# Thirty-four instead of twenty-three feed-forward tiles woven into the gathers of a graph layer, on one core

## The chip, the core and the metric

One NeuronCore of a Trainium2 chip runs the whole kernel in one launch. The time is that of the device for one execution, in microseconds, and the kernel before has a median of 3245.24 us over three runs. TensorE is PE in the profile (its weight loads are PEld), VectorE DVE, ScalarE ACT, GpSimd POOL and SyncE SP. [...]

## The reference, cut to what matters

The layer takes 6250 nodes of 512 values and 100,000 edges, sorted by destination. Everything is float32.

```python
xn = _layernorm(x)
agg = segment_sum(xn[col], row)                    # 100,000 rows gathered and added
x = x + relu(xn @ self_w.T + self_b + agg @ neigh_w.T + neigh_b)  \
      + mix(xn)                                    # linear attention, then feed-forward
x = x + moe(_layernorm(x))                         # 8 experts, 2 chosen

# mix(x):
x = x + o @ Wo + bo                                # o: q scaled, times a small matrix
h = layernorm(x, g2, be2)
return x + gelu(h @ W1 + b1) @ W2 + b2
```

Since the product with `neigh_w` is linear, the kernel forms `y = xn @ neigh_w.T` first and gathers rows of `y`.

## The kernel before, in words

The nodes lie in 49 tiles of 128 rows. The kernel is a row of blocks. A block ends when all five engines have reached its end, and only then does the next begin. In order: stage A (edges sorted into places by tile, weights split in a high and a low part), a stage for q, k and v, a stage for the attention sums and for `y` and the self part, the **front stage** (lines 1274 to 1497), the **gather stage** (lines 1553 to 1817), a stage for the second norm and the router, and the experts.

Products are made of three: high times high, high times low, low times high (`split_products`, line 170). So each operand is transposed by TensorE into PSUM, copied by ScalarE (the high part) and subtracted by VectorE (the low part) before it is used.

**Scatters.** The sorted edges are written out by GpSimd, one column of 128 records an indirect DMA, 782 columns in all. `SCAT_A`, `SCAT_B` and `SCAT_C` are the numbers of turns of 17 columns in the first three stages. The rest goes in the front stage, in `SCAT_LAST` turns of `SCAT_E` columns: 34 turns of 4 (`scatter_step`, line 200; line 1328).

**The front stage.** Its loop runs over `FRONT` = 26 tiles as a software pipeline (`stages`, line 58): in turn t each engine does one step each of several tiles, in a fixed order. For a tile, VectorE scales q (`scaled_q`), TensorE transposes it and multiplies it with the attention matrix `wmix` (`attention`), VectorE adds the product to the input (`y_statistics`: Y, the statistics). GpSimd makes the inverse root of the variance (`root`, two instructions, between its scatters). VectorE normalizes (`normal`), TensorE transposes (`turn_u`) and multiplies with W1 (`first_products`), VectorE adds the bias (`bias`), ScalarE applies gelu, TensorE transposes (`turn_hidden`) and multiplies with W2 (`second_products`). `sum_up` puts input plus Y in one of two buffers XM, `mixed` adds the last product, SyncE stores XM. ScalarE's queue loads `agg`, the table of 49 tiles on which the gather stage adds, in seven loads at the start.

**The gather stage.** 834 gathers of 128 rows of `y` each are in 139 turns of six. GpSimd issues them one by one into twelve buffers: gather j of turn t waits for the product of gather j in turn t-2 (line 1601). For each, TensorE multiplies a one-hot matrix with the gathered rows into bank j of six (`spread`, line 1608), once VectorE has added that bank of the turn before. VectorE makes the next turn's one-hot matrices (`hot`, line 1695), and then adds the six banks to rows of `agg` (`add`, line 1708), each addition waiting for the one before.

The other `FUSED` = 23 tiles have their attention and feed-forward steps woven into this stage, one tile in `STEPS` = 6 turns. There is one buffer of each kind and one PSUM bank (PM) for all of a tile's products and transposes. The order is written out by hand: on TensorE in `tile` (line 1649), on VectorE in `tile` and `first_half` (lines 1794 to 1803), where `turn` puts one step behind the second addition and one behind the fourth.

```python
                def tile(m):
                    spread(m * STEPS, 0, lambda: turn_q(m))
                    attention(m)
                    spread(m * STEPS + 1, 1)
                    spread(m * STEPS + 2, 0)
                    turn_u(m)
                    spread(m * STEPS + 3, 1)
                    first_products(m)
```

The step given to `spread` stands between its third and fourth product.

## Time and profile before

| | us |
|---|---|
| median of three runs | 3245.24 |
| lowest, highest | 3242.31, 3249.57 |
| the profiled execution | 3247.74 |
| its span, first to last instruction | 3246.0 |
| DVE busy in the span | 2233.2 (69%) |
| PE busy | 2803.4 (86%) |
| POOL busy | 2175.1 (67%) |

Busy is the time inside instructions; waits and issue are not in it. The shares are means over stages with different limits, so they are read stage by stage. A row of a timeline has the start of an instruction in us from the span's start, its duration, engine, line, names and shape, and in square brackets how long the engine stood idle before it and what released it. Two rows' starts on one engine, subtracted, give what a step costs in its place, which can be less than its duration, since consecutive instructions overlap.

### The profile page before, as it was taken

How to read it: one execution, taken by the hardware profiler on the slowest of the kernel's cores; microseconds unless marked ns; L12 is line 12 of the kernel's file. 1: busy time of each engine (PE TensorE's matmuls, PEld its weight loads, DVE VectorE, ACT ScalarE, POOL GpSimd, SP SyncE). 2: the span in 40 equal slices, each digit the busy share in tenths (PEclk: the TensorE clock that was granted, in tenths of full speed). 3: DMA queues.
4: the chain of work that ended last, by engine and by line, in shares of the span. 5: the costliest groups of instructions: out<-in, count | busy, mean ns of one | idle time of the engine just before them, and what ended most of it. 6: DMA issues, size and time to landing. Idle time of an engine off the chain costs nothing. (4 is left out here: it accounts for less than half of the span.)

```text
span 3246.0 us, 44093 instructions
## 1 busy us (share of the span) xinstructions
PE 2803.4 (86%) x11444; PEld 1829.2 (56%) x11445; DVE 2233.2 (69%) x3546; ACT 683.6 (21%) x1191; POOL 2175.1 (67%) x2497
## 2 busy tenths in 40 slices
PE   4969999979968857988999999999998696799898
PEld 1538888836557736763433333343333594688687
DVE  9955555566576626867777777777777798566566
ACT  1003333301111102421001101010101363233333
POOL 0047777678888877757777777777777443566565
PEclk9879999989989978999999999999999656899999
DMA  3414444456656645437777777777777883577564
GB/s 105 126 52 150 153 154 152 137 192 224 208 179 218 238 137 173 133 105 233 227 224 232 232 229 226 226 231 229 229 225 208 223 297 104 175 265 247 164 207 150
DMA packets 283694, 618.40 MB, mean 191 GB/s; under 512 B 57670, under 2 KB 62799, under 8 KB 283624
## 3 DMA queue, kind: packets, MB, share of 16 engines
q0 software_dynamic: 120416, 316.67, 33.0%
q1 hardware_dynamic: 135656, 249.51, 22.7%
q10 hardware_dynamic: 27552, 51.39, 4.4%
q8 instruction: 31, 0.51, 0.1%
q14 instruction: 39, 0.32, 0.0%
HBM read 461.65 MB, written 161.39 MB: 192 GB/s over the span
## 5 line engine op out<-in xcount | busy, mean ns | idle before, releaser
L212 POOL DMA_INDIRECT rec_d<-rec,to x782 | 884.0, 1130 | 229.3 <-issue 223.9
L1602 POOL DMA_INDIRECT gathered<-y_d,table x834 | 808.0, 969 | 260.9 <-issue 149.7
L1615 PE MATMUL PA<-gathered,onehot 128*128 128x512 f32 x1668 | 828.0, 617 | 90.8 <-DMA gathered<-y_d,table 75.5
L1712 DVE TENSOR_TENSOR agg<-agg,PA 128x512 f32 x834 | 570.9, 685 | 255.6 <-PE PA L1615 188.6
L1615 PEld LDWEIGHTS PA<-gathered,onehot 128*128 128x128 f32 x1668 | 278.7, 189 | 549.8 <-DVE agg L1712 304.2
L2448 DVE TENSOR_TENSOR ZLm<-PTZm,ZHm 128x512 fp32r<-128x512 f32 x112 | 77.5, 692 | 153.5 <-ACT ZHm L2422 153.5
L206 POOL COPY to<-place_i 128x17 int32 (+3 forms) x72 | 17.7, 246 | 196.4 <-DVE place_i L607 172.1
L2337 POOL DMA_INDIRECT ZX<-zx_d,from_m x112 | 122.4, 1093 | 29.6 <-issue 21.8
L2377 PE MATMUL PHm<-e_hi,ZHm 128*128 x448 | 136.2, 304 | 3.4 <-DVE ZLm L2448 3.1
L1697 DVE TENSOR_TENSOR onehot<-PC,row_f 128x768 f32<-128x768 f32 x139 | 132.2, 951 | 0.0
L2377 PE MATMUL PHm<-e_hi,ZLm 128*128 x448 | 126.3, 282 | 0.0
L2377 PE MATMUL PHm<-e_lo,ZHm 128*128 x448 | 126.2, 282 | 0.0
L1881 POOL TENSOR_TENSOR XMp<-XMp,b_rows 128x512 f32<-128x512 f32 x49 | 63.3, 1294 | 79.2 <-DMA XMp<-xm_d 79.2
L1081 DVE TENSOR_REDUCE dots<-QA 128x56 f32<-128x3584 f32 x28 | 108.5, 3877 | 0.1
L1066 DVE TENSOR_TENSOR SOc<-PW,bias_self 128x512 f32<-128x512 f32 x49 | 33.7, 688 | 104.2 <-PE PW L177 104.2
L734 DVE SCALAR_TENSOR_TENSOR V<-PB_v,r_all,bias_all 128x512 f32<-128x512 f32 x49 | 36.8, 750 | 99.2 <-PE PB_v L177 99.2
L2395 PE MATMUL PYm<-e_hi,HHm 128*128 x224 | 97.2, 434 | 7.9 <-DVE HLm L2468 3.8
L2386 PE MATMUL PTZm<-ident,ZX 128*128 128x128 f32 x448 | 71.9, 284 | 37.0 <-DMA ZX<-zx_d,from_m 36.4
L729 DVE SCALAR_TENSOR_TENSOR KT<-PB_k,r_all,bias_all 128x512 f32<-128x512 f32 x49 | 36.8, 750 | 92.0 <-PE PB_k L177 92.0
L2416 ACT ACTIVATE HBm<-HBm,w_m 128x256 f32<-128x256 f32 x112 | 57.1, 510 | 202.2 <-DVE HBm L2442 202.2
L451 PE MATMUL ps_pos<-placed,ident 128*128 128x391 f32 x100 | 52.2, 660 | 49.4 <-DVE placed L530 49.4
L1002 ACT ACTIVATE XHc<-PTc 128x512 fp32r<-128x512 f32 x49 | 29.2, 596 | 299.2 <-PE PTc L929 299.1
(449 smaller groups left out, 6673.7 us busy)
## 6 DMA issues: line engine op xcount, KB each, us to landing
Qc<-q_d SPq DMA_DIRECT2D x14, 1792.0 KB, 16.8
Kc<-k_d SPq DMA_DIRECT2D x14, 1792.0 KB, 10.7
gathered<-y_d,table POOLq DMA_INDIRECT x834, 3.8
xn_d<-XN SPq DMA_DIRECT2D x49, 256.0 KB
q_d<-Q SPq DMA_DIRECT2D x49, 256.0 KB, 2.0
k_d<-K SPq DMA_DIRECT2D x49, 256.0 KB
v_d<-V SPq DMA_DIRECT2D x49, 256.0 KB, 2.1
XNc<-xn_d ACTq DMA_DIRECT2D x49, 256.0 KB, 5.9
```

Of the source, the lines that this page charges most:

```text
L212: e.indirect_dma_start(dest, bass.IndirectOffsetOnAxis(to[s][0:rows, j:j + 1], 0), rec[s][0:rows, 2 * j:2 * j + 2], None).then_inc(scat.se ...
L1081: e.tensor_reduce(dots[s][:, :, i * H:(i + 1) * H], heads(QA), AX.X, ALU.add)\
L1602: e.indirect_dma_start(gathered[t % 2][j][:, :], None, y_d, bass.IndirectOffsetOnAxis(table[:, GRP * t + j, 0:1], 0))\
L1615: e.matmul(PA[j][:, :], onehot[s][:, j, :], gathered[s][j][:, :], start=True, stop=True)\
L1697: e.tensor_tensor(onehot[s][:, :, :], PC[:, :].unsqueeze(1).broadcast_to([P, GRP, P]), row_f[:, bass.ds(GRP * t, GRP)].unsqueeze(2).broadc ...
L1712: e.tensor_tensor(rows, rows, PA[j][:, :], ALU.add).then_inc(f_add.sem, 1)
L1881: e.tensor_tensor(XM[s][:, :], XM[s][:, :], b2_rows[:, :], ALU.add).then_inc(f_xb.sem, 1)
L2337: e.indirect_dma_start(ZX[s][:, :], None, table, bass.IndirectOffsetOnAxis(from_m[:, s:s + 1], 0))\
L2377: mm = e.matmul(PH[s % 2][:, 0:HID], a[:, s % 2, c, :], b[:, bass.ds(n, 1), c, :].rearrange("p e n -> p (e n)"), start=(c == 0 and i == 0) ...
L2386: mm = e.transpose(PTZ[s % 2][:, c, :], ZX[s][:, c * P:(c + 1) * P], ident[:, :])
L2395: mm = e.matmul(PY[s % 2][:, :], a[:, s % 2, m, :], b[:, bass.ds(n, 1), m, :].rearrange("p e n -> p (e n)"), start=(m == 0 and i == 0), st ...
L2448: e.tensor_tensor(ZL[:, s % 2, :, :], PTZ[s % 2][:, :, :], ZH[:, s % 2, :, :].bitcast(F32), ALU.subtract).then_inc(f_zl.sem, 1)
```

## The change

`FUSED` goes from 23 to 34 and `STEPS` from 6 to 4, so the front stage has 15 tiles, and the woven tiles take 136 of the 139 turns, four each. A woven turn has up to two steps behind its second addition and up to two behind its fifth. On TensorE the transposes of u and of the hidden rows stand in the middle of a `spread`. In the front stage the inverse root is a square root on ScalarE (`deviation`) and a reciprocal on VectorE (`root`), as the woven tiles have it already, and XM has four buffers, the two new ones in memory that is free there. The first 21 tiles of `agg` are loaded in three loads at the start, the other 28 two a turn. The scatters are redistributed: two turns of 17 in stage A instead of one, and 17 turns of 7 in the front stage instead of 34 of 4.

```diff
-        SCAT_A, SCAT_B, SCAT_C = 1, 18, 19
-        SCAT_E, SCAT_LAST = 4, 34
-        FUSED = 23
+        SCAT_A, SCAT_B, SCAT_C = 2, 18, 19
+        SCAT_E, SCAT_LAST = 7, 17
+        FUSED = 34
         FRONT = TILES - FUSED
-        STEPS = 6
+        STEPS = 4
...
-        XM = Es.two("XMe", [P, D])
+        XMS = 4
+        XM = [*Es.two("XMe", [P, D]), qsum, ksum]
...
-        AGG_LOADS = 7
+        AGG_FIRST, AGG_SIZE, AGG_LOADS = 3, 7, 2
+        AGG_REST = TILES - AGG_FIRST * AGG_SIZE
...
-                def root(t, s):
-                    e.wait_ge(f_mv.sem, f_mv.after(t))
-                    e.wait_ge(f_u.sem, f_u.freed(t))
-                    e.wait_ge(f_rs.sem, f_rs.after(t - 1))
-                    e.tensor_tensor(sc[:, :], mv[s][:, 1:2], eps_c, ALU.add).then_inc(f_rs.sem, 1)
-                    e.wait_ge(f_rs.sem, f_rs.after(t, 1))
-                    e.tensor_tensor(rs[s][:, :], sc[:, :], mhalf, ALU.pow).then_inc(f_rs.sem, 1)
...
-                stages(e, SCAT_LAST, (0, scatter), (-EARLY_TURNS, root_of_front))
+                stages(e, SCAT_LAST, (0, scatter))
...
+                def deviation(t, s):
+                    e.wait_ge(f_mv.sem, f_mv.after(t))
+                    e.wait_ge(f_rs.sem, f_rs.freed(t))
+                    e.activation(sc[s][:, :], mv[s][:, 1:2], ACT.Sqrt, bias=eps_c).then_inc(f_dev.sem, 1)
+
+                def load_agg(t, s):
+                    if not (isinstance(t, int) and t >= AGG_REST // AGG_LOADS):
+                        for i in range(AGG_LOADS):
+                            u = AGG_FIRST * AGG_SIZE + AGG_LOADS * t + i
+                            e.dma_start(agg[:, bass.ds(u * D, D)], tile_rows(self_d, u)).then_inc(s_agg, 16)
+
+                stages(e, FRONT, (1, high_u), (2, deviation), (3, load_agg), (1, gelu), (4, high_q), (1, high_hidden))
...
+                def root(t, s):
+                    e.wait_ge(f_dev.sem, f_dev.after(t))
+                    e.wait_ge(f_u.sem, f_u.freed(t))
+                    e.reciprocal(rs[s][:, :], sc[s][:, :]).then_inc(f_rs.sem, 1)
...
                     spread(m * STEPS, 0, lambda: turn_q(m))
                     attention(m)
                     spread(m * STEPS + 1, 1)
-                    spread(m * STEPS + 2, 0)
-                    turn_u(m)
-                    spread(m * STEPS + 3, 1)
+                    spread(m * STEPS + 2, 0, lambda: turn_u(m))
                     first_products(m)
-                    spread(m * STEPS + 4, 0)
-                    turn_hidden(m)
-                    spread(m * STEPS + 5, 1)
+                    spread(m * STEPS + 3, 1, lambda: turn_hidden(m))
                     second_products(m)
...
-                def turn(t, s, after_two=None, after_four=None, ahead=True):
+                def turn(t, s, after_two=(), after_five=(), ahead=True):
...
-                        if j == 1 and after_two:
-                            after_two()
-                        if j == 3 and after_four:
-                            after_four()
-
-                def first_half(m):
-                    turn(m * STEPS + 1, 1, lambda: y_of(m), lambda: y_statistics(m))
-                    turn(m * STEPS + 2, 0, lambda: sum_up(m), lambda: normal(m))
-                    turn(m * STEPS + 3, 1, lambda: low_u(m))
-
-                def tile(m):
-                    first_half(m)
-                    turn(m * STEPS + 4, 0, lambda: bias(m), lambda: scaled_q(m + 1))
-                    turn(m * STEPS + 5, 1, lambda: low_hidden(m), lambda: xn_with_bias(m + 1))
-                    turn(m * STEPS + 6, 0, lambda: mixed(m), lambda: low_q(m + 1))
+                        for step in {1: after_two, 4: after_five}.get(j, ()):
+                            step()
+
+                def tile(m, last=False):
+                    turn(m * STEPS + 1, 1, [lambda: y_of(m)], [lambda: y_statistics(m)])
+                    turn(m * STEPS + 2, 0, [lambda: normal(m)], [lambda: low_u(m), lambda: sum_up(m)])
...
+                        turn(m * STEPS + 3, 1, [lambda: bias(m), lambda: scaled_q(m + 1)],
+                             [lambda: low_hidden(m), lambda: xn_with_bias(m + 1)])
+                        turn(m * STEPS + 4, 0, [lambda: mixed(m)], [lambda: low_q(m + 1)])
```

Three places in the built program. First VectorE at the end of a woven tile, in the turn that holds `mixed` and `low_q` (L1712 and L1719 are `add`, place by place; rows of registers are left out). Before:

```order
L1712 TENSOR_TENSOR agg<-agg,PA 128x512
L1781 TENSOR_TENSOR records<-PM,records 128x512
L1712 TENSOR_TENSOR agg<-agg,PA 128x512
L1712 TENSOR_TENSOR agg<-agg,PA 128x512
L1726 TENSOR_TENSOR AL<-PM,AH 128x512
L1712 TENSOR_TENSOR agg<-agg,PA 128x512
L1712 TENSOR_TENSOR agg<-agg,PA 128x512
```

Now:

```order
L1719 TENSOR_TENSOR agg<-agg,PA 128x512
L1788 TENSOR_TENSOR records<-PM,records 128x512
L1719 TENSOR_TENSOR agg<-agg,PA 128x512
L1719 TENSOR_TENSOR agg<-agg,PA 128x512
L1719 TENSOR_TENSOR agg<-agg,PA 128x512
L1733 TENSOR_TENSOR AL<-PM,AH 128x512
L1719 TENSOR_TENSOR agg<-agg,PA 128x512
```

The low part of q (AL) has moved behind the fifth addition, and one addition is left behind it in the turn.

Second TensorE around the transposes of u (ksum, into PM), in the turn that holds `normal`. Before:

```order
L1615 MATMUL PA<-gathered_2,onehot 128x512
L1615 MATMUL PA<-gathered_3,onehot 128x512
L1615 MATMUL PA<-gathered_4,onehot 128x512
L1615 MATMUL PA<-gathered_5,onehot 128x512
L1632 MATMUL PM<-ident,ksum 128x128 x4
L1615 MATMUL PA<-gathered_0,onehot 128x512
```

Now:

```order
L1626 MATMUL PA<-gathered_2,onehot 128x512
L1643 MATMUL PM<-ident,ksum 128x128 x4
L1626 MATMUL PA<-gathered_3,onehot 128x512
L1626 MATMUL PA<-gathered_4,onehot 128x512
L1626 MATMUL PA<-gathered_5,onehot 128x512
L177 MATMUL PM<-w_hi,AH 128x256
```

Three gathers' products of the same turn now stand behind the transposes, and the first products follow within the turn.

Third GpSimd in the front stage, one turn of its loop. Before:

```order
L206 COPY to<-place_i 128x4
L207 COPY rec<-records 128x8
L210 TENSOR_TENSOR pace<-zeros 128x1
L212 DMA rec_d<-rec,to 107008x2 x4
L1320 TENSOR_TENSOR sc_e<-mv_e,consts 128x1
L1322 TENSOR_TENSOR rs_e<-sc_e,consts 128x1
```

Now:

```order
L206 COPY to<-place_i 128x7
L207 COPY rec<-records 128x14
L210 TENSOR_TENSOR pace<-zeros 128x1
L212 DMA rec_d<-rec,to 107008x2 x7
```

The two instructions of the root are gone, and a turn has seven scatters.

## Rows read from the trace of the kernel before

**Rows 1.** Stages: from:to, length, busy us (count) by engine, granted clock, DMA share, GB/s
```profile
1190.00:1457.00 267.00, 207.63 (x1056) 160.89 (x1056) 173.56 (x352) 80.47 (x133) 187.59 (x290) 0.89 0.48 155
1465.60:2545.00 1079.40, 972.34 (x2588) 413.63 (x2588) 821.15 (x1296) 111.68 (x161) 807.37 (x834) 1.00 0.77 224
```
**Rows 2.** Front stage, VectorE: the Y line (durations ns, first and last start), timeline row
```profile
L1469 DVE TENSOR_TENSOR Ye<-PO,XNe x26: 691/692/693, 1237.2 to 1438.0; 128x512 f32<-128x512 f32 x26
1421.07 0.69 DVE L1490 TENSOR_TENSOR XMe<-Xe,Ye 128x512 f32<-128x512 f32 x1 [1.24 <-DMA xm_d<-XMe]
```
**Rows 3.** GpSimd: timeline rows, and the scatters' group of 1264 to 1430
```profile
201.04 0.97 POOL L212 DMA_INDIRECT rec_d<-rec,to  x1 [0.30 <-issue]
222.41 0.20 POOL L206 COPY to<-place_i 128x17 int32<-128x17 int32 x1 [20.40 <-POOLq L377]
1194.72 1.00 POOL L212 DMA_INDIRECT rec_d<-rec,to  x1 [0.27 <-issue]
...
L212 POOL DMA_INDIRECT rec_d<-rec,to x85 | 88.0, 1036 | 24.4 <-issue 24.1 <-DVE mv_e L1474 0.3
```
**Rows 4.** Gather stage, 1470 to 2500: GpSimd's group (busy, mean ns, idle before)
```profile
L1602 POOL DMA_INDIRECT gathered<-y_d,table x809 | 783.6, 969 | 246.6 <-issue 144.2 <-PE PA L1615 102.4
```
**Rows 5.** Gather stage: VectorE's timeline from the turn with mixed on
```profile
2021.21 0.69 DVE L1712 TENSOR_TENSOR agg<-agg,PA 128x512 f32 x1 [0.70 <-PE PA L1615]
...
2022.73 0.68 DVE L1781 TENSOR_TENSOR records<-PM,records 128x512 f32<-128x512 f32 x1
...
2025.14 0.69 DVE L1712 TENSOR_TENSOR agg<-agg,PA 128x512 f32 x1 [1.12 <-PE PA L1615]
2025.74 0.68 DVE L1726 TENSOR_TENSOR AL<-PM,AH 128x512 fp32r<-128x512 f32 x1
...
2030.55 0.69 DVE L1712 TENSOR_TENSOR agg<-agg,PA 128x512 f32 x1 [1.73 <-PE PA L1615]
2031.46 0.69 DVE L1712 TENSOR_TENSOR agg<-agg,PA 128x512 f32 x1 [0.23 <-PE PA L1615]
2032.07 0.68 DVE L1746 TENSOR_TENSOR qsum<-PM,records 128x512 f32<-128x512 f32 x1
...
2033.58 0.69 DVE L1712 TENSOR_TENSOR agg<-agg,PA 128x512 f32 x1 [0.23 <-DVE agg L1712]
...
2035.11 0.69 DVE L1712 TENSOR_TENSOR agg<-agg,PA 128x512 f32 x1
...
2036.63 0.95 DVE L1697 TENSOR_TENSOR onehot<-PC,row_f 128x768 f32<-128x768 f32 x1
2037.50 0.68 DVE L1712 TENSOR_TENSOR agg<-agg,PA 128x512 f32 x1
```
**Rows 6.** Gather stage: VectorE and TensorE around normal and the u transposes
```profile
1995.08 0.15 DVE L1764 RECIPROCAL rs_f<-sc_f 128x1 f32<-128x1 f32 x1
1995.27 0.70 DVE L1770 TENSOR_SCALAR ksum<-qsum,mv_f,rs_f 128x512 f32<-128x512 f32 x1
...
1996.52 1.02 PE L1615 MATMUL PA<-gathered,onehot 128*128 128x512 f32 x2
```
**Rows 7.** Gather stage: TensorE's timeline in first and second products, q transposes
```profile
2003.63 0.28 PE L177 MATMUL PM<-w_lo,AH 128*128 128x256 f32 x1
...
2004.92 1.45 PE L1615 MATMUL PA<-gathered,onehot 128*128 128x512 f32 x3
...
2018.88 0.40 PE L177 MATMUL PM<-w_lo,HHf 128*128 128x512 f32 x1
...
2020.04 2.74 PE L1615 MATMUL PA<-gathered,onehot 128*128 128x512 f32 x6
2023.47 0.66 PE L1622 MATMUL PM<-ident,place_i 128*128 128x128 f32 x4 [0.69 <-DVE records L1781]
```
**Rows 8.** Gather stage: VectorE's bias and ScalarE's gelu
```profile
2007.62 0.41 DVE L1776 TENSOR_TENSOR place_i<-PM,b_rows 128x256 f32<-128x256 f32 x1
2008.07 0.42 ACT L1679 ACTIVATE place_i<-place_i 128x256 f32<-128x256 f32 x1 [9.44 <-DVE place_i L1776]
```

More of the change, by code:

```diff
@@ L1304, in store @@
                     e.dma_start(tile_rows(xm_d, t), XM[s][:, :]).then_inc(xm_out.sems[s], 16)
-                stages(e, FRONT, (6, load_qs), (4, load_xn), (3, load_x), (0, store))
-                for s in range(2):
-                    e.wait_ge(xm_out.sems[s], xm_out.after(FRONT - 1 - s, (FRONT - 1 - s) % 2))
-                e.wait_ge(s_agg, 16 * AGG_LOADS)
+                stages(e, FRONT, (6, by_two(load_qs)), (4, by_two(load_xn)), (3, by_two(load_x)), (0, store), period=XMS)
+                for t in range(FRONT - XMS, FRONT):
+                    e.wait_ge(xm_out.sems[t % XMS], xm_out.after(t, t % XMS))
+                e.wait_ge(s_agg, 16 * (AGG_FIRST + AGG_REST))
             @block.gpsimd
@@ L1385, in _ @@
             def _(e):
-                for i in range(AGG_LOADS):
-                    n = TILES // AGG_LOADS
+                for i in range(AGG_FIRST):
+                    n = AGG_SIZE
                     e.dma_start(agg[:, i * n * D:(i + 1) * n * D].rearrange("p (t d) -> p t d", d=D),
@@ L1495, in mixed @@
                     e.tensor_tensor(XM[s][:, :], PF[:, :], XM[s][:, :], ALU.add).then_inc(f_xm.sem, 1)
-                stages(e, FRONT, (1, low_u), (1, sum_up), (3, xn_with_bias), (3, y_statistics), (1, bias), (5, scaled_q),
-                       (2, normal), (4, low_q), (0, mixed), (1, low_hidden))
+                stages(e, FRONT, (1, by_two(low_u)), (1, sum_up), (3, by_two(xn_with_bias)), (3, by_two(y_statistics)),
+                       (1, by_two(bias)), (5, by_two(scaled_q)), (2, by_two(root)), (2, by_two(normal)),
+                       (4, by_two(low_q)), (0, mixed), (1, by_two(low_hidden)), period=XMS)
         Es.close()
@@ L1788, in turn @@
                         add(t, j, values[j])
-                        if j == 1 and after_two:
-                            after_two()
-                        if j == 3 and after_four:
-                            after_four()
-                def first_half(m):
-                    turn(m * STEPS + 1, 1, lambda: y_of(m), lambda: y_statistics(m))
-                    turn(m * STEPS + 2, 0, lambda: sum_up(m), lambda: normal(m))
-                    turn(m * STEPS + 3, 1, lambda: low_u(m))
-                def tile(m):
-                    first_half(m)
-                    turn(m * STEPS + 4, 0, lambda: bias(m), lambda: scaled_q(m + 1))
-                    turn(m * STEPS + 5, 1, lambda: low_hidden(m), lambda: xn_with_bias(m + 1))
-                    turn(m * STEPS + 6, 0, lambda: mixed(m), lambda: low_q(m + 1))
+                        for step in {1: after_two, 4: after_five}.get(j, ()):
[3 more added lines that the diff above has]
+                    turn(m * STEPS + 2, 0, [lambda: normal(m)], [lambda: low_u(m), lambda: sum_up(m)])
+                    if last:
+                        turn(m * STEPS + 3, 1, [lambda: bias(m)], [lambda: low_hidden(m)])
+                        turn(m * STEPS + 4, 0, [lambda: mixed(m)], ahead=m * STEPS + 5 < turns)
+                    else:
+                        turn(m * STEPS + 3, 1, [lambda: bias(m), lambda: scaled_q(m + 1)],
+                             [lambda: low_hidden(m), lambda: xn_with_bias(m + 1)])
+                        turn(m * STEPS + 4, 0, [lambda: mixed(m)], [lambda: low_q(m + 1)])
                 hot(0, 0)
@@ L1807, in _ @@
                 xn_with_bias(0)
-                turn(0, 0, None, lambda: low_q(0))
+                turn(0, 0, (), [lambda: low_q(0)])
                 with e.Fori(0, FUSED - 1, 1) as m:
                     tile(m)
-                last = FUSED - 1
-                first_half(last)
-                turn(last * STEPS + 4, 0, lambda: bias(last))
-                turn(last * STEPS + 5, 1, lambda: low_hidden(last))
-                turn(last * STEPS + 6, 0, lambda: mixed(last), ahead=last * STEPS + 7 < turns)
-                for t in range(last * STEPS + 7, turns):
+                tile(FUSED - 1, last=True)
+                for t in range(FUSED * STEPS + 1, turns):
                     turn(t, t % 2, ahead=t + 1 < turns)
```

25 lines of the change are left out of this document (12 added, 13 removed).

## Prediction

> **What bounds the kernel now.** I read four views: the table by stage, the instruction groups of GpSimd, the timelines of VectorE and TensorE inside one woven tile, and the front stage's own rows.
>
> The table [rows 1] gives two stages that the change resizes. The front stage (26 tiles of attention and feed-forward) takes 267.0 us, 1190 to 1457, and the gather stage, with 23 more tiles woven in, runs from its first one-hot at 1465.6 to the last addition, which ends at 2544.2: 1078.6 us. In the gather stage look at the shares: PE 972 of 1079 busy, DVE 821, POOL 807. None is full, so the groups must tell. In 1470 to 2500, POOL issued 809 gathers, busy 783.6 us and idle 246.6, and the idle time is the issue gap of about 0.30 us behind each one [rows 4]: 1030.2 / 809 = 1.273 us a gather, 7.64 a turn of six, 45.8 a tile of six turns. GpSimd sets the pace. What matters next is how close the chain of VectorE and TensorE is to the same pace.
>
> The front stage is different: between its first and last Y row [rows 2] lie 200.8 us for 25 tiles, 8.03 each, and each time VectorE stands 1.24 us before the XM row, released by the store of XM [rows 2].
>
> **The front stage: 11 tiles go, and GpSimd becomes its end.** The inverse root leaves GpSimd: two instructions a tile. ScalarE gets a square root with its table, VectorE a reciprocal of 0.15 to 0.19 us [rows 6]. Four XM buffers take away the 1.24 us. Per tile 8.03 - 1.24 + 0.19 = 7.0; I take 7.1, since the attention product needs QL and Y needs the product, a loop that leaves VectorE little more room. The first Y is at 1237.2, so the 15th would be at 1237.2 + 14 x 7.1 = 1336.6. The way from the last Y to the end, 1438.0 to 1457.0, is 19: tile work ends at 1356, or some 5 earlier if the thinner agg loads (three blocks of seven tiles ahead, the other 28 tiles two a turn) let the weights through sooner. ScalarE's new work, a root and two 256 KB loads a tile, I cost at nothing: VectorE's seven microseconds hide it.
>
> GpSimd, though, now has 17 turns of 7 scatters, 119 instead of 136, and nothing else. In the busy part of the stage one took 1.036 plus 0.287 of gap (88.0 and 24.4 us over 85) [rows 3], and a turn adds its copies, about 0.45. From the first scatter at 1194.7 [rows 3]: 119 x 1.323 + 16 x 0.45 = 164.6, to 1359.3; then landing, the last wait and the drain. I take 3.8 for these, what GpSimd needed in the first stage after its last scatter's start at 201.0, with no root in between. So the front ends near 1363, not 1457: **-93.5 us**. GpSimd, not the tiles, is what ends last. Bounds: 1.27 per scatter (the gap in the quiet stage [rows 3]: 0.97 + 0.30) gives -100; all at 1.45 gives -79.
>
> The Trainium skill, "SBUF — State Buffer", section "Who interferes with whom", says that VectorE with two SBUF inputs and GpSimd reading SBUF lock each other out for a whole instruction, not in shares. Were each scatter held by one 0.69 us row, the front would end about 80 later and the sum 80 higher; the 1.036 of rows 3, beside 0.97 when VectorE rests, says that a scatter loses 0.07 on average, so the measured value stays.
>
> **Stage A: one more turn of 17 scatters.** GpSimd stood 20.40 us before the next stage [rows 3]. Seventeen scatters at 1.30 plus 0.45 are 22.5, and the finish takes 3.8 after the last start: from 201.0 to 227.3, against the stage's end at 222.2. **+5 us**, between +3 and +7.
>
> **The gather stage: 34 tiles of four turns.** The sum of busy time says that it fits. GpSimd needs 24 x 1.273 = 30.6 us for four turns, VectorE's instructions some 29, TensorE's some 28. But the order of each engine is fixed, TensorE may be at most one turn (six banks) ahead, and the tile has five places where one waits for the other. I lay one tile out, in turns A (y, statistics), B (normal, low_u, sum_up), C (bias, low_hidden), D (mixed, low_q), from the start of one low_q to that of the next. No gather is late in it.
>
> The lengths, all on VectorE [rows 5] unless said: addition to addition 0.91 (2030.55 to 2031.46); an addition to another row, the one-hot too, or a feed-forward row to the next addition, 0.60 to 0.61; statistics in between 1.53 (2033.58 to 2035.11); one-hot to addition 0.87 (2036.63 to 2037.50). low_q to the first addition of the next turn, with the attention product on TensorE in between, 4.81 (2025.74 to 2030.55). mixed to the fourth addition of its turn, with the q transposes in between, 2.41 (2022.73 to 2025.14). A gather's product start to the addition that reads it, 1.17 (2020.04 to 2021.21) [rows 5, 7]. normal to the product behind the u transposes 1.25 (1995.27 to 1996.52) [rows 6]. First products 12 x 0.117 = 1.41, second 6 x 0.232 = 1.39 [rows 7].
>
> 1. low_q to normal: 4.81 + 0.91 + 0.61 + 0.60 + 0.92 + 0.91 + 1.53 + 0.61 + 0.87 + 0.91 + 0.61 + 0.19 = 13.48. The additions no longer hide the attention product, because low_q stands behind the fifth addition now and only one is left.
> 2. The u transposes stand in the middle of turn B, behind its third product, and wait for normal, which VectorE does behind its second addition. Before, they stood behind all six. To the fourth addition 1.25 + 1.17 = 2.42.
> 3. To low_u 1.52. To the first addition of C, through low_u (0.68), its signal (0.05), first products and product: 3.31. To bias 1.52.
> 4. The hidden transposes stand in the middle of C: bias to gelu 0.45, gelu 0.42 [rows 8], then, chosen from the u transposes (0.5 for four), 0.08 of signal and 0.30 for two, and the product 1.17: 2.42. To low_hidden 1.52.
> 5. To D's first addition, through low_hidden 0.42, 0.05, second products 1.39, 1.17: 3.03. To mixed 1.52, to the fourth addition 2.41, to low_q 1.52.
>
> Together 34.67 us, against 30.6 of GpSimd. The same lengths in the old order give 44.8 for six turns, just under GpSimd's 45.8: two turns fewer save about 12 of plain additions, and 2 come back as waits. So the bound moves from GpSimd to the waits between VectorE and TensorE; GpSimd will wait for a free buffer instead.
>
> The stage: 11.7 to the first A (its one-hot, as now), 33 x 34.67 = 1144.1, the last tile 33, two bare turns 14: 1202.8 against 1078.6. **+124 us.** My uncertainty of a tile is 0.5 us, so 17 us of the whole. Everything behind this stage, and the second and third stage, has the same instructions.
>
> **Sum.** +5 - 93.5 + 124 = +35.5. The profiled execution took 3247.74 us (span 3246.0 and 1.74 around it), so 3283; it stood 2.5 above the median of 3245.24, so the median becomes **3281 us**. About 0.2%, 6.5 us, is what a measurement of this kernel can tell from no change.
>
> **Rivals.**
> - *GpSimd keeps the pace (the other side).* If the buffers (twelve gathers, six banks) hid every wait, four turns would take 30.6 and the stage its 1078.6: -93.5 + 5, median **3157 us**. For it: all busy sums fit. Against: rows 5 show VectorE standing 1.7 us for TensorE even with two spare turns. It decides below 30.6 us a tile; the total breaks even at 33.6. Chance 0.08.
> - *Half of the waits hide*, TensorE being further ahead than I laid it: 32.6 us a tile, 33 x 2.07 = 68 less, **3213 us**. Against: four of the five waits are for a row of the same turn, which no lead helps. Chance 0.06.
> - *The clock falls.* TensorE will stand 2.8 us before the u transposes of each tile (third product done 11.4, normal done 14.2). The clock's two levels are 1.2 and 2.4 GHz. The gather stage had a granted 1.00 throughout, with stands of 0.69 us before the q transposes [rows 1, 7]; the front stage, with longer ones, a mean of 0.89 [rows 1]. If every attention product ran at half of the clock, 12 x 0.232 = 2.8 us more, 34 tiles, +95: **3376 us**. Against: the share of busy TensorE stays near 80%. The Trainium skill, "TensorE: Matmul & The Clock Gate", section "HAM oscillation — how this bites in real kernels", says that bursts with waits in between re-throttle again and again. Chance 0.06.
> - *My forecast*, 0.80; its own range is 3258 to 3304.
>
> **How the numbers follow.** The forecast's lower tail reaches 3246 with a tile of 33.8 and a front 6 us shorter; 3308 is a tile of 35.2 and a front 10 us longer. Range 3246 to 3308: it leaves out the two faster cases (0.14) and the clock with the upper tail. Faster by over 0.2%: 0.14; within: 0.05, the forecast's lower edge; slower: 0.81.
>
> **What would show it.** Gather stage about 1203 us; low_q to low_q 34.7; VectorE's wait before the addition behind the attention product 2.2 us longer than its additions; TensorE standing near 2.8 us before the u transposes; GpSimd's gathers 1.44 apart, idle on TensorE's products. In the front, no wait before XM, a Y every 7.1, and GpSimd's last scatter near 1359 + 5. I am wrong if gathers keep 1.27, or if the granted clock in the stage is below 1.00.

## The result and the profile after

The changed kernel takes **3324.05 us** (median of 4 executions, 3321.83 to 3330.22), the kernel before 3245.71 beside it: ratio 1.024 [1.0227, 1.0252]. The sign was forecast, the size was not: +78 us, where the sum said +35.5 and the range ended at 3308.

First the table by stage, in the form of [rows 1]; the last two rows are two stretches of equal length inside the gather stage.

```profile
1201.60:1373.40 171.80, 121.42 (x616) 95.82 (x616) 103.97 (x224) 79.52 (x116) 130.90 (x170) 0.85 0.54 174
1382.00:2620.00 1238.00, 1041.60 (x3028) 511.77 (x3028) 882.10 (x1449) 165.03 (x238) 799.11 (x834) 0.96 0.70 205
1815.00:1950.00 135.00, 112.50 (x342) 55.81 (x341) 98.49 (x163) 19.03 (x27) 88.11 (x94) 0.99 0.71 211
1960.00:2095.00 135.00, 113.94 (x331) 56.40 (x330) 95.54 (x159) 18.15 (x27) 86.49 (x91) 0.95 0.69 207
```

The granted clock of the gather stage is 0.96 and was 1.00. It isn't spread evenly: where it is 0.99 GpSimd issues 94 gathers in 135 us, where it is 0.95 only 91. Set out against the steps of the prediction, in microseconds of the two profiled executions:

| stretch | before | after | difference | predicted |
|---|---|---|---|---|
| start to the second stage's first copy | 222.4 | 234.0 | +11.6 | +5 |
| from there to the first one-hot of the gather stage | 1243.2 | 1148.0 | -95.2 | -93.5 |
| gather stage, first one-hot to the last addition's end | 1078.6 | 1237.7 | +159.1 | +124.2 |
| rest | 701.8 | 704.1 | +2.3 | 0 |

So two terms are off: 34.9 us in the gather stage and 6.6 us in stage A. The groups of the gather stage, 1385 to 2600 (busy, mean ns, idle before and its releasers), answer to [rows 4]:

```profile
L1613 POOL DMA_INDIRECT gathered<-y_d,table x827 | 793.0, 959 | 421.9 <-PE PA L1626 252.1 <-issue 169.8
L1719 DVE TENSOR_TENSOR agg<-agg,PA 128x512 f32 x819 | 560.1, 684 | 344.7 <-PE PA L1626 319.9 <-DVE agg L1719 23.7
L1643 PE MATMUL PM<-ident,ksum 128*128 128x128 f32 x136 | 27.8, 338 | 85.4 <-DVE ksum L1777 85.4
```

GpSimd no longer sets the pace: it waits 252.1 us for products to free its buffers. VectorE stands 319.9 us before additions, and TensorE 85.4 us before the transposes of U, 2.5 us a tile (four transposes each). The start of each one-hot gives the length of every turn. In most tiles A takes 9.71 us, B 8.9 to 9.8, C 8.54, D 8.25; six tiles, three of them in the stretch of 1815 to 1950, have a B of 8.16. With that B the sum is 34.65; the prediction's was 34.67. Four rows of VectorE in such a tile: low_q, the addition behind the attention product, normal and the next low_q.

```profile
1856.28 0.68 DVE L1733 TENSOR_TENSOR AL<-PM,AH 128x512 fp32r<-128x512 f32 x1
...
1861.10 0.69 DVE L1719 TENSOR_TENSOR agg<-agg,PA 128x512 f32 x1 [2.67 <-PE PA L1626]
...
1869.76 0.55 DVE L1777 TENSOR_SCALAR ksum<-qsum,mv_f,rs_f 128x512 f32<-128x512 f32 x1
...
1890.92 0.68 DVE L1733 TENSOR_TENSOR AL<-PM,AH 128x512 fp32r<-128x512 f32 x1
```

All of the excess is in turn B of the other tiles. TensorE's timeline in one of them (start, duration, line, tiles, number of instructions, idle before):

```profile
2006.55 2.31 PE L1626 MATMUL PA<-gathered,onehot 128*128 128x512 f32 x5
2011.40 0.66 PE L1643 MATMUL PM<-ident,ksum 128*128 128x128 f32 x4 [2.54 <-DVE ksum L1777]
2011.89 4.44 PE L1626 MATMUL PA<-gathered,onehot 128*128 128x512 f32 x6
2016.28 0.39 PE L177 MATMUL PM<-w_hi,AH 128*128 128x256 f32 x1
```

TensorE stands 2.54 us (the prediction had 2.8), and the six matmuls behind the transposes (three gather products) take 4.44 us; six take 2.74 wherever the clock is full. Four of the six start 0.85 us apart instead of 0.43, which is half speed, 1.2 instead of 2.4 GHz. VectorE shows the cost; its additions of the same time, with what they waited for:

```profile
2011.26 0.68 DVE L1719 TENSOR_TENSOR agg<-agg,PA 128x512 f32 x1
2013.23 0.69 DVE L1719 TENSOR_TENSOR agg<-agg,PA 128x512 f32 x1 [1.29 <-PE PA L1626]
2014.94 0.69 DVE L1719 TENSOR_TENSOR agg<-agg,PA 128x512 f32 x1 [1.02 <-PE PA L1626]
```

1.71 us between two additions that the prediction put 0.91 apart. Between the first tile's end and the last one-hot the trace's record of the granted clock has 27 short stretches at half, about one a tile; before there were two, at the stage's ends.

Stage A. GpSimd's timeline after its second turn of 17 scatters began:

```profile
213.48 1.02 POOL L212 DMA_INDIRECT rec_d<-rec,to  x1 [0.31 <-issue]
214.80 5.84 POOL L212 DMA_INDIRECT rec_d<-rec,to  x1 [0.30 <-issue]
220.95 0.96 POOL L212 DMA_INDIRECT rec_d<-rec,to  x1 [0.30 <-issue]
...
228.52 0.96 POOL L212 DMA_INDIRECT rec_d<-rec,to  x1 [0.30 <-issue]
233.97 0.20 POOL L206 COPY to<-place_i 128x17 int32<-128x17 int32 x1 [4.49 <-POOLq L376]
```

One scatter took 5.84 us; the three ahead of it took 1.02 or 1.03, those behind it 0.96. VectorE beside it:

```profile
212.26 2.73 DVE L641 SCALAR_TENSOR_TENSOR wlo_v<-raw_v,gcol,whi_v 128x512 fp32r<-128x512 f32 x4
214.91 2.49 DVE L641 SCALAR_TENSOR_TENSOR wlo_neigh<-raw_neigh,whi_neigh 128x512 fp32r<-128x512 f32 x4
217.32 2.49 DVE L641 SCALAR_TENSOR_TENSOR wlo_self<-raw_self,whi_self 128x512 fp32r<-128x512 f32 x4
219.73 1.01 DVE L646 TENSOR_SCALAR bucket_of_tile<-ps_pos 1x836 int32<-1x836 f32 x1
```

The held scatter lies over the eight wlo_neigh and wlo_self rows, each of which reads two SBUF tiles, with no gap between them (0.60 us from start to start). They end at 219.81, and it ends 0.83 us later, at 220.64. The rows before them (wlo_q, wlo_k, wlo_v) read two tiles and a column of scales, also without a gap, 0.66 us from start to start, and held nothing for long: the five scatters beside them took 1.02 to 1.29 us. All later kernels with this scatter turn have the hold (5.17 to 5.84 us), e3 and e4, without it, don't. Such holds were in the kernel before, in a stage that the prediction didn't read: from 670 to 1142, 33 scatters take 3.5 to 4.6 us. Each lies beside one of the 35 two-input rows of 3.88 us in that stretch and ends 0.83 to 0.85 us after it. The 28 reductions there, as long but with one input (L1081), hold none: a scatter beside them takes 0.96 to 1.01 us. One that was held, and VectorE's row beside it:

```profile
706.89 4.64 POOL L212 DMA_INDIRECT rec_d<-rec,to  x1 [0.30 <-issue]
```
```profile
706.81 3.88 DVE L1076 SCALAR_TENSOR_TENSOR QA<-Kc,q_row 128x3584 f32<-128x3584 f32 x1
```

The Trainium skill, "SBUF — State Buffer", section "Who interferes with whom", says that VectorE's second port pair is shared with GpSimd under an exclusive lock. The prediction turned it down on the mean of the front's scatters [rows 3]. It agrees with the held scatters, down to their ends, and with the reductions. It doesn't tell why the rows with the column of scales, or the front's short two-input rows, cost a scatter mostly 0.05 to 0.07 us; no run here takes that apart.

In the front stage there is no wait before XM left, as forecast, but a Y comes every 7.44 us (1242.2 to 1346.4, 14 steps), not every 7.1. In the middle of the stage the steps alternate between 7.04 and 7.95. One long one, first VectorE, then ScalarE:

```profile
1300.07 0.41 DVE L1447 TENSOR_TENSOR HL<-PHT,HH 128x256 fp32r<-128x256 f32 x1
1301.68 0.69 DVE L1447 TENSOR_TENSOR UL<-PTU,UH 128x512 fp32r<-128x512 f32 x1 [1.21 <-ACT UH L1396]
```
```profile
1299.76 1.28 ACT L1396 ACT_TABLE_LOAD   x1 [0.20 <-PE PTU L1343]
1301.06 0.60 ACT L1396 ACTIVATE UH<-PTU 128x512 fp32r<-128x512 f32 x1
1301.67 1.28 ACT L1416 ACT_TABLE_LOAD   x1
1302.97 0.29 ACT L1416 ACTIVATE sc_e<-mv_e,consts 128x1 f32<-128x1 f32 x1
1303.28 1.28 ACT L1401 ACT_TABLE_LOAD   x1
```

ScalarE loads a table for the root and one for gelu in nearly every tile, and in five of the fifteen a third one for the copy of U; VectorE then waits 1.21 us. But this third load and its wait aren't new. The kernel before has them in about every second tile, and in such a tile VectorE hardly stood before XM:

```profile
1396.68 0.69 DVE L1442 TENSOR_TENSOR UL<-PTU,UH 128x512 fp32r<-128x512 f32 x1 [1.21 <-ACT UH L1402]
1397.65 0.69 DVE L1490 TENSOR_TENSOR XMe<-Xe,Ye 128x512 f32<-128x512 f32 x1 [0.27 <-DMA xm_d<-XMe]
```

There the wait before XM was mostly 1.31 and 0.27 us by turns, 20.9 us over 26 tiles or 0.80 each, not 1.24 each time as the prediction has it. 8.03 - 0.80 + 0.19 is 7.42, against the 7.44 measured. The slower rate costs the changed kernel nothing, since GpSimd's scatters end the stage (last start at 1370.9; the last tile row ends at 1363.0).

### The profile page after: what moved, and what is told of

Read it like the earlier page. It is cut to its first block and busy times, and to the rows that moved or that the text cites. A ratio compares the mean times of both kernels' runs of the same rounds, so it can differ in the third digit from the quotient of the medians.

```text
span 3323.8 us, 44047 instructions
## 1 busy us (share of the span) xinstructions
PE 2786.9 (84%) x11444; PEld 1863.1 (56%) x11445; DVE 2225.7 (67%) x3572; ACT 735.8 (22%) x1251; POOL 2128.3 (64%) x2397
## 5 line engine op out<-in xcount | busy, mean ns | idle before, releaser
L1613 POOL DMA_INDIRECT gathered<-y_d,table x834 | 799.8, 959 | 430.0 <-PE PA L1626 252.7
L1626 PE MATMUL PA<-gathered,onehot 128*128 128x512 f32 x1668 | 793.9, 620 | 26.5 <-DMA gathered<-y_d,table 25.7
L1719 DVE TENSOR_TENSOR agg<-agg,PA 128x512 f32 x834 | 570.4, 684 | 352.9 <-PE PA L1626 326.7
L1626 PEld LDWEIGHTS PA<-gathered,onehot 128*128 128x128 f32 x1668 | 318.9, 199 | 358.3 <-issue 316.2
L1643 PE MATMUL PM<-ident,ksum 128*128 128x128 f32 x136 | 27.8, 338 | 85.4 <-DVE ksum L1777 85.4
```

What stands on the lines that cost most here:

```text
L1613: e.indirect_dma_start(gathered[t % 2][j][:, :], None, y_d, bass.IndirectOffsetOnAxis(table[:, GRP * t + j, 0:1], 0))\
L1626: e.matmul(PA[j][:, :], onehot[s][:, j, :], gathered[s][j][:, :], start=True, stop=True)\
L1719: e.tensor_tensor(rows, rows, PA[j][:, :], ALU.add).then_inc(f_add.sem, 1)
```

## Experiments

The theory: all of the 34.9 us are the clock, which TensorE's stand before the transposes of U lets fall. Eleven kernels were run, each timed in turn with the kernel before. In the table the gather stage runs from its first one-hot to the end of the last addition; the stretches at half clock are counted in the woven part.

| kernel | median us | ratio to before | turns A, B, C, D (us, typical) | half-clock stretches | gather stage |
|---|---|---|---|---|---|
| changed | 3324.05 | 1.024 | 9.71, 8.9-9.8, 8.54, 8.25 | 27 | 1237.7 |
| e1 | 3291.56 | 1.0146 | 9.70, 8.16, 8.53, 8.26 | 0 | 1204.5 |
| e2 | 3275.55 | 1.0094 | 9.71, 7.26, 8.54 (9: 10.0), 8.26 | 9 | 1190.0 |
| e3 | 3211.58 | 0.9895 | six turns, 45.2 a tile | 0 | 1063.9 |
| e4 | 3326.11 | 1.0248 | as changed | 23 | 1233.3 |
| e5 | 3277.33 | 1.0113 | 9.71, 7.72, 8.54, 8.25 | 0 | 1191.9 |
| e6 | 3267.47 | 1.0077 | 8.30, 7.40, 10.16, 8.25 | 32 | 1185.3 |
| e7 | 3272.84 | 1.0101 | 9.70, 7.26, 7.28, 9.89 | 32 | 1186.6 |
| e8 | 3215.47 | 0.9908 | 8.30, 7.40, 7.28, 8.26 to 11.15 | 20 | 1136.0 |
| e9 | 3245.01 | 1.0011 | 8.30, 8.17, 8.54, 8.25 | 0 | 1160.1 |
| e10 | 3153.75 | 0.9731 | 7.7 to 13.6, 7.27, 7.28, 6.61 | 4 | 1067.9 |
| e11 | 3156.91 | 0.9740 | 7.7 to 8.3, 8.2 to 8.9, 7.28, 6.61 | 1 | 1071.7 |

**e1: work for TensorE in the stand, no wait moved.**

```diff
                 def turn_u(m):
+                    for i in range(20):
+                        e.transpose(PMT[:, i % C, :], ident[:, :], ident[:, :])
                     e.wait_ge(f_u.sem, f_u.after(m))
```

> The changed kernel, and in turn B TensorE issues 20 transposes of the identity into the bank PMT (free at that place) between the third product and its wait for U, about 2.3 us of work in a stand of 2.7 us. Theory (the stand lets the granted clock fall to half for one short stretch, and the four or five gather products behind it then start 0.85 us apart instead of 0.43): the granted clock of the gather stage is 1.00 again, turn B takes 8.16 us in every tile instead of 9.0 to 9.8 in most, the gather stage falls from 1237.7 to about 1203 us and the time from 3324 to 3286 to 3292. Rival (the slow products wait for data of the gathers or share a port with the 12 records before them, the clock has nothing to do with it): turn B stays where it is, the time stays within 5 us of 3324 or rises by what the transposes delay.

3291.56 us, ratio 1.0146 [1.0129, 1.0163]. TensorE's timeline at the place:

```profile
2027.88 2.35 PE L1642 MATMUL PM<-ident 128*128 128x128 f32 x20
2030.58 0.66 PE L1648 MATMUL PM<-ident,ksum 128*128 128x128 f32 x4 [0.36 <-DVE ksum L1782]
2031.08 2.74 PE L1626 MATMUL PA<-gathered,onehot 128*128 128x512 f32 x6
```

The same wait ends at the same point of the tile, with 2.35 us of it filled, and the six matmuls are back at 2.74 us. Every turn B but the last takes 8.16 us, and the gather stage 1204.5 (predicted: 1202.8). 33.2 us over 27 stretches: 1.23 us each. Nothing was taken out of the program; useless work was put in, and it became 1% faster. The rival falls.

**e2: the transposes of U behind all six products, as in the kernel before.**

```diff
-                    spread(m * STEPS + 2, 0, lambda: turn_u(m))
+                    spread(m * STEPS + 2, 0)
+                    turn_u(m)
```

> The changed kernel with the transposes of U behind all six products of turn B instead of behind the third. TensorE's stand stays, now about 1.8 us long (2009.6 to 2011.4 in the stretch read), and the products four to six are ahead of it, so the additions four to six no longer wait for it. Theory (what costs is the half-clock products on the path of the additions): turn B takes 8.2 us or less (additions 0.9 us apart, low_u and sum_up in them), the gather stage 1190 to 1205 us, the time 3276 to 3292. Rival one (a stand of any length at this place drops the clock, now under the first products and turn C): turn C grows by 1 us, the time stays above 3310. Rival two (the chain through U is what sets the tile, wherever its transposes stand): the tile stays at 35.7 us, the time within 5 us of 3324.

3275.55 us, 1.0094 [1.0077, 1.0111], at the lower edge of the range expected. Turn B falls to 7.26: the additions four to six no longer stand behind U. Rival one is partly true: nine tiles have a turn C of about 10.0, with first products at half speed. One of them:

```profile
2023.13 0.66 PE L1643 MATMUL PM<-ident,ksum 128*128 128x128 f32 x4
2026.16 0.58 PE L177 MATMUL PM<-w_hi,AH 128*128 128x256 f32 x1 [2.38 <-DVE AL L1734]
2026.54 0.41 PE L177 MATMUL PM<-w_lo,AH 128*128 128x256 f32 x1
2026.75 0.41 PE L177 MATMUL PM<-w_hi,AL 128*128 128x256 f32 x1
```

They start 0.21 us apart; in [rows 7] they took 0.117 each. So putting the wait in the middle of the spread was a loss of its own (0.9 us of turn B), beside the clock's.

**e3: the front stage alone.** The kernel before with the deviation on ScalarE, the reciprocal on VectorE and four row buffers; 23 tiles of six turns, the scatters split as before.

```diff
-                stages(e, SCAT_LAST, (0, scatter), (-EARLY_TURNS, root_of_front))
+                stages(e, SCAT_LAST, (0, scatter))
...
+        XM = [*Es.two("XMe", [P, D]), qsum, ksum]
...
+                stages(e, FRONT, (1, high_u), (2, deviation), (1, gelu), (4, high_q), (1, high_hidden))
```

> The kernel before with only the front stage's new machinery: deviation by ScalarE's square root and DVE's reciprocal, four row buffers; the split of scatters (1, 18, 19 turns of 17, then 34 of 4), 26 front tiles, 23 woven tiles of six turns and the seven loads of agg stay as before. Theory (the inverse root on GpSimd, 1.24 us of wait and the two operations, set the 8.03 us of a front tile; GpSimd then needs 136 issues of 1.27 us and 34 turns' overhead of 0.8 us, about 200 us, and the tiles 26 x 7.2 + 20, about 207): the front takes 205 to 220 us instead of 267, all later stages as before, time 3185 to 3200. Rival (front tiles are bound elsewhere, by the DVE queue at 7.9 us each): front 225 to 240, time 3205 to 3220.

3211.58 us, 0.9895 [0.9879, 0.9912]: 34.6 faster. The time lies in the rival's range, but neither account holds: the front is 17 us shorter, where one had it 47 to 62 shorter and the other 27 to 42. The expectation set the tiles' own length (about 207) against the 267.0 us of the stage's window [rows 1], 47 of which lie ahead of the first Y [rows 2] and don't change. Y to Y is 7.43 us instead of 8.03, and the front ends 17.1 us earlier. Another 14.7 us came from the gather stage, whose code is the same. The granted clock is 1.00 in both. GpSimd's gathers of 1500 to 2450, before and in e3:

```profile
L1602 POOL DMA_INDIRECT gathered<-y_d,table x747 | 723.5, 969 | 227.7 <-issue 129.9 <-PE PA L1615 97.8
```
```profile
L1607 POOL DMA_INDIRECT gathered<-y_d,table x756 | 720.5, 953 | 230.3 <-issue 131.9 <-PE PA L1620 98.4
```

The mean issue took 953 instead of 969 ns, start to start mostly 1.251 instead of 1.264, and 834 x 0.013 = 11 of the 14.7. Why is open: the changed kernel has 1.251 too, e4 has 1.258, with no difference in these instructions.

**e4: one turn of scatters in stage A, as before.**

```diff
-        SCAT_A, SCAT_B, SCAT_C = 2, 18, 19
-        SCAT_E, SCAT_LAST = 7, 17
+        SCAT_A, SCAT_B, SCAT_C = 1, 18, 19
+        SCAT_E, SCAT_LAST = 8, 17
```

> The changed kernel with one early turn of 17 scatters in the first stage as before instead of two; the last stage of scatters has 17 turns of 8 instead of 7. Theory (GpSimd ends both stages in the changed kernel: its second turn of scatters put 11.6 us on the first stage, one issue among them held 5.84 us): the first stage ends 11 to 12 us earlier, the front 17 x 1.27 = 21.6 us later less up to 8 us of what tiles already wait; in sum 3324 + 2 to + 10. Rival (the tiles end the front, GpSimd has the room): the front grows by less than 5 us, and the time falls by 7 us or more, to 3317 or less.

3326.11 us, 1.0248 [1.0231, 1.0265], not to be told from the changed kernel. Stage A ends at 221.9, 12.1 earlier, and GpSimd waits for it again ([20.49] in its timeline, where the changed kernel has 4.49). The front is 24.8 longer, and the gather stage, with four fewer half-clock stretches, 4.4 shorter. These add up to 8 us and the medians differ by 2; the profiled execution of e4 was 6.8 above its median. So GpSimd ends both stages, and the early turn bought with 12 us what it would have cost 25 to do later; forecast had been 5 against 22.

**e5: e2 and a filler ahead of the wait for U** (14 transposes of the identity, behind all six products).

> The kernel of e2 (transposes of U behind all six products of turn B) with 14 transposes of the identity ahead of the wait for U, about 1.6 us. In e2 every fourth or fifth tile has a turn C of 9.9 to 10.1 us instead of 8.5, with the first products 0.21 us apart instead of 0.12; ahead of them TensorE stands twice, up to 1.0 us before U's transposes and 2.6 us before the first products. Theory (the two stands together let the clock fall; filling the first is enough): all turns C 8.53, the gather stage 1190 - 9 x 1.45 = 1177 us, the time 3262. Rival (the stand of 2.6 us alone does it, the filler changes nothing): still some 9 long turns C, the time within 4 us of 3275.6.

3277.33 us, 1.0113 [1.0096, 1.013]. No half-clock stretch is left and every turn C is 8.54, so the rival, by which the filler changes nothing, is out. The theory of two stands isn't shown either: in e2's rows TensorE doesn't stand before the transposes of U. What the filler did was to delay them, and the stand behind them, before the first products, fell from 2.38 to 1.48 us:

```profile
2024.55 1.69 PE L1642 MATMUL PM<-ident 128*128 128x128 f32 x14
2026.07 0.60 PE L1648 MATMUL PM<-ident,ksum 128*128 128x128 f32 x4
2028.16 0.38 PE L177 MATMUL PM<-w_hi,AH 128*128 128x256 f32 x1 [1.48 <-DVE AL L1739]
```

The time didn't fall, since the delay has its price. Turn B is 7.72 instead of 7.26, 34 x 0.46 = 15.6 us, against 9 x 1.45 = 13 won. A filler pays only as long as the engine would have stood.

**e6: the attention product inside turn A.** It tests the prediction's largest wait, 4.81 from low_q to the next addition. From e2:

```diff
-                    attention(m)
-                    spread(m * STEPS + 1, 1)
+                    spread(m * STEPS + 1, 1, lambda: attention(m))
...
-                    turn(m * STEPS + 1, 1, [lambda: y_of(m)], [lambda: y_statistics(m)])
+                    turn(m * STEPS + 1, 1, (), [lambda: y_statistics(m)], after_three=[lambda: y_of(m)])
```

> The kernel of e2 with the attention product moved into the middle of the next six gather products, and the step y behind the third addition of turn A instead of the second. It tests the prediction's term for turn A (9.70 us: DVE stands from 2010.3 to 2013.9, because TensorE is in the twelve attention products and no gather product is ready). Theory (that stand is the price): three additions lie beside the attention product, y comes some 1 us earlier against the end of the turn, turn A takes 8.6 to 8.8 us, the time falls by 34 x 1.0 to 3235 to 3245. Rival (what sets turn A is the chain low part, attention product, y, statistics, and additions come behind y whatever their number before it): turn A stays at 9.5 to 9.8 us, or the delay turns up in turn B, the time within 8 us of 3275.

3267.47 us, 1.0077 [1.006, 1.0094]. Turn A falls from 9.71 to 8.30, more than expected, so the wait was where the prediction had put it. Yet 3235 to 3245 us was missed: the ratio falls only from 1.0094 to 1.0077, and the gather stage by 4.7 us. Turn C now takes 10.16 in 32 of the 34 tiles:

```profile
1781.69 0.60 PE L1643 MATMUL PM<-ident,ksum 128*128 128x128 f32 x4
1784.54 0.38 PE L177 MATMUL PM<-w_hi,AH 128*128 128x256 f32 x1 [2.25 <-DVE AL L1733]
...
1785.50 0.41 PE L177 MATMUL PM<-w_hi,AH 128*128 128x256 f32 x1
...
1786.78 3.63 PE L1626 MATMUL PA<-gathered,onehot 128*128 128x512 f32 x6
```

**e9: e6 with the filler of e5**, to tell whether e6's turn C is the clock or the chain.

> The kernel of e6 (attention product inside turn A's products) with the 14 transposes of the identity of e5 ahead of the wait for U. In e6 turn A fell from 9.70 to 8.29 us, but turn C rose from 8.5 to 10.15 in every tile, with the granted clock at half for 31 stretches of 3.4 us. Theory (what e6 won in turn A it lost to the clock, not to the chain): turn C 8.53 in all tiles, no low stretch in the steady part; turn B rises from 7.40 to at most 7.85 by the fillers, as e5's did (7.26 to 7.72); the tile 32.9, the gather stage 1187 - 34 x 1.2 = 1146 us, the time 3228 to 3238. Rival (a needed wait moved from A to C): turn C stays above 9.5, the time 3255 or above.

3245.01 us, 1.0011 [1.0002, 1.0021]. No stretch at half clock, turn C 8.54 in every tile but the last, with a stand of 1.48 us before the first products: the clock it was. 3228 to 3238 was missed because the filler, again, delayed the transposes of U: turn B is 8.17 and not 7.85, 34 x 0.32 = 11 us.

**e7: the first products inside turn C, the hidden transposes behind it.** From e2:

```diff
-                    first_products(m)
-                    spread(m * STEPS + 3, 1, lambda: turn_hidden(m))
+                    spread(m * STEPS + 3, 1, lambda: first_products(m))
+                    turn_hidden(m)
```

> The kernel of e2 with the first products in the middle of the six gather products of turn C instead of ahead of them, and the transposes of the hidden rows behind all six. Three gather products then lie in the 2.6 us for which TensorE stands before the first products. Theory (the stand is filled with needed work: the clock stays at 1.00 in turn C and the additions of turn C start 0.7 us earlier): all turns C about 7.8 us, turn D 8.3 to 8.8 since the hidden rows' transposes come later; the time 3240 to 3262. Rival (the hidden rows' chain is what sets turns C and D; moving its transposes behind the products gives back what is won): the sum of C and D 16.8 us or more, the time 3262 or above.

3272.84 us, 1.0101 [1.0084, 1.0118]. Turn C is 7.28, 1.26 less; turn D 9.89, 1.63 more. TensorE's timeline in D:

```profile
1997.85 0.50 PE L177 MATMUL PM<-w_hi,HHf 128*128 128x512 f32 x1 [2.48 <-DVE HLf L1734]
...
1999.37 4.41 PE L1626 MATMUL PA<-gathered,onehot 128*128 128x512 f32 x6
```

The stand was moved, not removed, and the clock's fall went with it. The rival (the chain through the hidden rows gives it back) predicts the same sum of C and D; what speaks for the clock are the 4.41 us of six matmuls, e7's own first tile, which has no half-clock stretch and a D of 8.26, and e8, where all tiles without one have 8.26. The ratio, 1.0101, is that of e2 within the noise.

**e8: e6 and e7 together.**

> The kernel of e2 with both moves of e6 and e7. Theory (the two stands are at different places of the tile and do not share cover): the gains add up, the tile takes 31.6 to 32.2 us instead of 33.7 to 35.2, the gather stage about 1120 to 1130 us, the time 3205 to 3225, below the 3246 of the kernel before. Rival (GpSimd becomes the bound at 24 x 1.251 + waits for buffers): the tile stops at 32.5 or more, the time 3230 or above.

3215.47 us, 0.9908 [0.9887, 0.993]: it beats the kernel before. Without a half-clock stretch a tile takes 31.2 us, with one 32.9, with a longer one 34.1. The four executions run from 3203.85 us, at a mean granted clock of 0.920, to 3222.50 at 0.909; the rows are from the last.

**e10: every product of the tile inside six gather products.** The second products go into the spread behind turn D, and the next tile's query transposes behind that. Then each stand of TensorE for a step of VectorE holds three gather products. From e8:

```diff
-                    spread(m * STEPS, 0, lambda: turn_q(m))
                     spread(m * STEPS + 1, 1, lambda: attention(m))
                     spread(m * STEPS + 2, 0)
                     turn_u(m)
                     spread(m * STEPS + 3, 1, lambda: first_products(m))
                     turn_hidden(m)
-                    second_products(m)
+                    spread(m * STEPS + 4, 0, lambda: second_products(m))
+                    if not last:
+                        turn_q(m + 1)
```

> The kernel of e8 with the second products, too, in the middle of six gather products (those of turn D's successor), and the transposes of the scaled query behind the six. TensorE's stand of 2.75 us before the second products (1796.7 to 1799.4 in e8) then holds three gather products. Theory (no stand over 2 us is left in a tile, the clock stays at 1.00): turns 8.3, 7.4, 7.3 and 7.3 us or what GpSimd allows (24 x 1.251 = 30.0 us a tile), the gather stage 1060 to 1080, the time 3150 to 3172. Rival (the query's chain is now late: transposes, high part, low part behind the second addition pair, so turn A grows; or the half clock comes at another place): the tile 32 us or more, the time 3200 or above.

**3153.75 us, 0.9731 [0.9714, 0.9748]**: 88 us faster than the kernel before as timed beside it (3241.51). Against the changed kernel that is, by the two ratios, about 165 us, and these come from an order of instructions alone. GpSimd's gathers of 1500 to 2400, changed kernel and e10:

```profile
L1613 POOL DMA_INDIRECT gathered<-y_d,table x607 | 581.7, 958 | 318.6 <-PE PA L1626 197.7 <-issue 120.9
```
```profile
L1613 POOL DMA_INDIRECT gathered<-y_d,table x713 | 682.8, 958 | 217.2 <-issue 153.8 <-PE PA L1626 63.4
```

713 gathers instead of 607 in 900 us. The shortest tiles take 28.9 us, less than GpSimd's 24 x 1.251 = 30.0, so GpSimd is the bound again (678 of the 712 steps from gather to gather are under 1.3 us), and every few tiles a turn A of 10 us or more pays for what the others ran ahead. The stage is 1067.9 us: this is the prediction's rival "GpSimd keeps the pace" (3157), which the changed kernel's order did not allow.

**e11: e10 with the filler of e5.**

> The kernel of e10 with 14 transposes of the identity ahead of the wait for U. Theory (clock): no low stretch in the steady part; if e10 has none, this one is up to 0.45 us a tile longer (the fillers run over the wait), 0 to + 15 us against e10; if e10 has them, this one is faster than e10 by 1.6 us for each. Rival (the stretches of half clock do not come from TensorE's stands): as many of them as in e10.

3156.91 us, 0.974 [0.9724, 0.9756], 3 us slower by the medians, within what the runs can tell, and in the range forecast for this case. One half-clock stretch is left in the woven part, where e10 had four: too few to decide anything against the rival here.

## Why the prediction was wrong in size

- **Front stage, -93.5: right, -95.2.** GpSimd does end it. Its last scatter starts at 1370.9, which is the predicted 1359.3 with stage A's 11.6 added. The tile rate of 7.1 was too low by 0.34. The step behind it, "each time VectorE stands 1.24 us before the XM row", was misread: it stood 0.80 on average, because in about every second tile the third table load had already taken its time. ScalarE's new work at nothing was right for VectorE. The miss cost nothing only because GpSimd ended the stage.
- **Stage A, +5: wrong, +11.6.** "Seventeen scatters at 1.30" took the spacing of the turn ahead; one scatter was held 4.9 us longer beside VectorE's run of two-input rows, and GpSimd's drain at the end took 2.85 instead of 1.45 us, together 6.3 of the 6.6. [Rows 3] hold no scatter beside such a run; the 33 held scatters of the kernel before stood in its own trace, unread.
- **Gather stage, lengths of the waits: right.** 34.67 us a tile was forecast and 34.65 measured wherever the clock is full: turn A with the attention product uncovered, B with its transposes in the middle, C and D. Nor is it luck: in a tile at full clock (1856.28 to 1890.92) low_q to normal takes the 13.48 us of item 1, and none of the other terms is off by more than 0.16. e6 shows that the wait in A is the one named, e2 the one in B.
- **Gather stage, the clock: wrong, and the step that failed.** Items 2 and 3 of the tile, "to the fourth addition" and "to low_u", were laid out at 2.4 GHz. The stand of 2.8 us was forecast and seen (2.54 by TensorE's row), and "the clock falls" was a rival at 0.06 and +95, with the fall placed on the attention product. It fell on what follows the stand at once, on the three gather products of turn B, in 27 of 34 tiles, at 1.23 us each: 33.2 us, shown by e1. With this and stage A's 6.6 the forecast of 3281 becomes 3321; of the 3 us that are left, 2.3 lie behind the gather stage, unexplained.
- The argument against that rival, that TensorE stays near 80% busy, carries nothing. TensorE was 84% busy over the stage (1041.6 of 1238) when its clock fell. The Trainium skill, "TensorE: Matmul & The Clock Gate", section "HAM oscillation — how this bites in real kernels", says that a loop of bursts and waits pays the fall in each round; this trace agrees in 27 of 34 rounds.
- The chance of "slower" held. The range was built on one uncertainty of 0.5 us a tile and no further reach to the clock's case, and that made it too narrow.

## What to carry to other kernels

When a weave is packed tighter, lay out each engine's waits in one round, as the sum did, and then ask of every long stand of TensorE (falls came here behind stands of 2.25 to 2.54 us) what it does to the matmuls behind it; price these at half speed, once a round. If a wait can't go, put needed work into it: the products of the neighbouring stream, half of them ahead of the wait and half behind. Removing one wait only may move the fall to the next one, as e6 and e7 did with 1.4 and 1.3 us a tile; only when all had cover (e10) did the whole sum arrive. And try the parts of a change one by one: e3, the front stage's part alone, took 34.6 us off where the whole change cost 78.

## What the runs showed of the hardware

- Twenty useless transposes a tile made the kernel 32 us faster (e1).
- How long the stand is doesn't settle whether the clock falls. Before the first products TensorE stands 2.38 us in e2 and the clock falls in 9 tiles; in e6 it stands 2.25 us and it falls in 32. The tiles of e6 and e7, with different waits and different places for the fall, take the same 34.1 us (8.30 + 7.40 + 10.16 + 8.25, and 9.70 + 7.26 + 7.28 + 9.89). That may mean that the tile's length and the fall hold each other; no run here shows it.
- A GpSimd scatter of 0.96 us took 5.84 beside eight two-input rows of VectorE without a gap, and 4.64 beside one of 3.88; each held scatter ended 0.83 to 0.85 us after the rows. Beside one-input rows of the same 3.88 us it took 0.96 to 1.01, and beside twelve rows with two tiles and a column of scales 1.02 to 1.29.
- A table load of ScalarE took 1.28 us, and the activation behind it started 0.02 us after its end (1301.06). Three came in one tile of the front.
- The same gather issue took mostly 1.251, 1.258 or 1.264 us from start to start, by the program it stood in: between the kernel before and e3 this is 11 us over 834, in a stage that the edit hadn't touched.
